# Attention rewritten with 512-wide matmuls over four heads, bank-pair maxima and layouts made by DMA

## The edit

The projection gives q and k of all 16 heads at once, one product each per batch. ScalarE and VectorE split them into a high and a low part, and six DMAs per batch write them into a scratch tensor in DRAM in the layout with three parts per head. Ten DMAs per step read them back: Q and K as they are, and KPAD and QPAD as block diagonals of four heads, so that one 512-wide matmul serves four heads for one pair of 128-row tiles. There are ten such pairs in the triangle, and four of them get a 512-wide mask. VectorE takes the maxima over two PSUM banks at a time. The maxima go as rows through VectorE's transpose and two DMA hops (`move_rows`) into QPAD. One bank (`misc`) serves where `mixp` and `turnp` did. The normalising of x moves from VectorE to ScalarE, all loops are unrolled, and the context matmuls of a step stand in two blocks. The projection of w_q and w_k from the host loses its repeated columns.

```diff
-            QUNITS = [(3, j, 1, 4 * P) for j in range(4)] + [(2, j, 1, 3 * P) for j in range(4)] + \
-                     [(1, 0, 2, 2 * P), (1, 2, 2, 2 * P), (0, 0, 4, P)]
+            PAIRS = [((3, 0), (3, 1)), ((3, 2), (3, 3)), ((2, 0), (2, 1)), ((0, 0), (2, 2)), ((1, 0), (1, 1))]
+            KUNITS = [(kb, qt) for kb in range(TPB) for qt in range(kb, TPB)]
+                        def store_qk(b):
+                            out = QK[:, b % 2]
...
+                            for w in range(2):
+                                sp.wait_ge(hi_ready, 2 * b + w + 1)
+                                for part in ((0, 1), (0, 2))[w]:
+                                    sp.dma_start(out[w, :, part * DK:(part + 1) * DK, :].bitcast(F32),
+                                                 HI[:, w, :].bitcast(F32)).then_inc(qk_out[b % 2], 16)
+                                sp.wait_ge(lo_ready, 2 * b + w + 1)
...
+                        def load_scoret(s):
...
+                            some_wait(sp, scoret_done, (s - 1) * NT)
+                            sp.dma_start(K[:, s % 2, :].bitcast(F32), QK[KW, b % 2, heads, :, :]).then_inc(scoret_in[s % 2], 16)
+                            for j in range(GH):
+                                sp.dma_start(QPAD[j * QR:j * QR + HEAD_ROWS, s % 2, j, :].bitcast(F32),
+                                             QK[QW, b % 2, g * GH + j, 0:HEAD_ROWS, :]).then_inc(scoret_in[s % 2], 16)
+                        def move_rows(s):
+                            sp.wait_ge(rows_ready, s + 1)
+                            sp.dma_start(MAXROWS[s % 2].rearrange("a r c -> (a r) c"), MXT[:, s % 2, :]).then_inc(rows_out[s % 2], 16)
+                            sp.wait_ge(rows_out[s % 2], 16 * (s // 2 + 1))
...
+                                sp.dma_start(QPAD[row:row + 2, s % 2, j, :].bitcast(F32)
+                                             .rearrange("h (q a c) -> h q a c", q=TPB, a=GH),
+                                             by_head[j]).then_inc(scoret_in[s % 2], 16)
...
+                        for s in range(STEPS):
+                            b, g = s // GROUPS, s % GROUPS
+                            if s + 1 < STEPS:
+                                load_scoret(s + 1)
+                                move_rows(s + 1)
+                            if g == 0 and b + 1 < B:
+                                store_qk(b + 1)
+                            if s + 3 < STEPS:
+                                load_score(s + 3)
...
+                        def pair_max(s, p):
+                            dve.wait_ge(score_done, s * NP + p + 1)
...
+                                read = bank.rearrange("p u (j k) -> p j u k", j=GH)
+                                nc.vector.tensor_reduce(out.rearrange("p o j -> p (o j)"), read, axis=AX.XY,
+                                                        op=ALU.max).then_inc(max_done, 1)
...
+                        def unit_score(s, u):
...
+                            last = nc.tensor.matmul(bank, Q[:, s % 2, qt * P:(qt + 1) * P],
+                                                    KPAD[:, s % 2, :, kb * P:(kb + 1) * P], start=True, stop=(qt != kb))
+                            if qt == kb:
+                                last = nc.tensor.matmul(bank, MASK[:, EYE, :], MASK[:, QMASK:QMASK + GH, :],
+                                                        start=False, stop=True)
...
+                        def unit_scoret(s, u):
+                            kb, qt = KUNITS[u]
+                            if u == 0:
+                                pe.wait_ge(scoret_in[s % 2], SCORET_LOADS * (s // 2 + 1))
+                            some_wait(pe, exp_done, s * NT + u - 1)
+                            last = nc.tensor.matmul(scoret[u % 2][:], K[:, s % 2, kb * P:(kb + 1) * P],
+                                                    QPAD[:, s % 2, :, qt * P:(qt + 1) * P], start=True, stop=(qt != kb))
+                            if qt == kb:
+                                last = nc.tensor.matmul(scoret[u % 2][:], MASK[:, EYE, :], MASK[:, KMASK:KMASK + GH, :],
+                                                        start=False, stop=True)
+                            last.then_inc(scoret_done, 1)
...
+                            for u in range(NT):
...
+                                if s > 0 and u == 2:
+                                    weigh(s - 1, (2, 3))
...
+                                    turn_ctx(s - 1)
...
+                                unit_scoret(s, u)
+                                if s + 2 < STEPS:
+                                    unit_score(s + 2, u)
+                                if u == 8:
+                                    weigh(s, (0, 1))
```

More of the change, by code:

```diff
@@ L40 @@
 NEG = -1e30
-EYE, QMASK, KMASK, QROW = 0, 1, 1 + GH, 3 + GH
-MASKS = QROW + TPB
+EYE, QMASK, KMASK = 0, 1, 1 + GH
+MASKS = 1 + 2 * GH
 CONST = {}
 _at = 0
-for _name, _width in (("bias_k", 1), ("pick_q", 1), ("pick_k", 1), ("ident", P), ("before", P), ("ones", P), ("rev", TILES * E), ("newexp", E * TILES),
+for _name, _width in (("ident", P), ("before", P), ("ones", P), ("rev", TILES * E), ("newexp", E * TILES),
                       ("tile0", SLOT_TILES), ("partition", 1), ("iota", P), ("tileno", TILES), ("cos", S), ("sin", S), ("newchunk", S)):
@@ L1134, in attention @@
                 CNT = tile("CNT", [P, S])
[L1135 to L1148, removed]
@@ L1153, in over_steps @@
[L1153 to L1166, removed]
@@ L1169, in attention @@
[L1169 to L1185, removed]
+                score = [ps(f"{n}score{i}", [P, 2, S], F32, c) for i in range(2)]
@@ new lines, in attention @@
+                scoret = [ps(f"{n}scoret{i}", [P, S], F32, c) for i in range(2)]
+                ctxp, misc = (ps(n + s, [P, S], F32, c) for s in ("ctxp", "misc"))
+                QK = nc.dram_tensor("qk_scratch", (2, 2, HA, QR, S), F32).ap()
+                MAXROWS = nc.dram_tensor("max_scratch", (2, GH, QR, QR), F32).ap()
+                names = ("weights_in", "rows_in", "zeros_set", "keys_zeroed", "queries_zeroed", "mask_ready", "xn_ready",
+                         "turned", "z_high", "z_ready", "w_high", "w_ready", "v_done", "v_ready", "qk_done", "hi_ready",
+                         "lo_ready", "score_done", "max_done", "rows_ready", "scoret_done", "exp_done", "ctx_done",
+                         "ctx_ready", "ctx_turned", "cn_ready", "cn_turned", "cnt_ready", "out_done", "x_done", "chain_m",
+                         "chain_c")
@@ new lines, in attention @@
+                (weights_in, rows_in, zeros_set, keys_zeroed, queries_zeroed, mask_ready, xn_ready,
+                 turned, z_high, z_ready, w_high, w_ready, v_done, v_ready, qk_done, hi_ready,
+                 lo_ready, score_done, max_done, rows_ready, scoret_done, exp_done, ctx_done,
+                 ctx_ready, ctx_turned, cn_ready, cn_turned, cnt_ready, out_done, x_done, chain_m,
+                 chain_c) = (sem(n + s) for s in names)
+                qk_out = [sem(f"{n}qk_out{h}") for h in range(2)]
@@ L1188, in attention @@
+                score_in = [sem(f"{n}score_in{h}") for h in range(2)]
+                scoret_in = [sem(f"{n}scoret_in{h}") for h in range(2)]
+                rows_out = [sem(f"{n}rows_out{h}") for h in range(2)]
+                SCORE_LOADS, SCORET_LOADS = 16 * (1 + GH), 16 * (1 + 2 * GH)
                 with nc.Block() as block:
@@ L1197, in _ @@
[L1197 to L1207, removed]
@@ L1208, in _ @@
-                        for g in range(GROUPS):
-                            sp.wait_ge(kpad_in[g], 16 * GH * B)
+                        for w in range(2):
+                            for h in range(2):
+                                sp.dma_start(QK[w, h, :, HEAD_ROWS:QR, :],
+                                             head_rows[w:w + 1].broadcast_to([HA, QR - HEAD_ROWS, S])).then_inc(rows_in, 16)
+                        def store_qk(b):
+                            out = QK[:, b % 2]
+                            if b >= 2:
+                                sp.wait_ge(score_in[1], SCORE_LOADS * ((b - 1) * GROUPS // 2))
+                                sp.wait_ge(scoret_in[1], SCORET_LOADS * ((b - 1) * GROUPS // 2))
+                            for w in range(2):
+                                sp.wait_ge(hi_ready, 2 * b + w + 1)
[3 more added lines that the diff above has]
+                                sp.wait_ge(lo_ready, 2 * b + w + 1)
+                                part = 2 - w
+                                sp.dma_start(out[w, :, part * DK:(part + 1) * DK, :].bitcast(F32),
+                                             LO[:, w, :].bitcast(F32)).then_inc(qk_out[b % 2], 16)
@@ L1211, in _ @@
+                        for h in range(2):
+                            sp.wait_ge(score_in[h], SCORE_LOADS * STEPS // 2)
+                            sp.wait_ge(scoret_in[h], SCORET_LOADS * STEPS // 2)
                     @block.vector
                     def _(dve):
```

(227 more changed lines are left out.)

337 lines of the change are left out of this document (105 added, 232 removed).

## The program it belongs to

```python
qkv = jnp.einsum('bsm,qhdm->qbhsd', layernorm(x), W_qkv)      # B=8, S=512, H=16, dk=8
Q, K, V = (qkv[0], qkv[1], qkv[2])
scores = jnp.einsum('bhqd,bhkd->bhqk', Q, K)
scores = jnp.where(causal_mask, NEG_INF, scores) * (1.0 / np.sqrt(dk))
attn = jax.nn.softmax(scores, axis=-1)
ctx = jnp.einsum('bhqk,bhkd->bhqd', attn, V)
x = x + jnp.einsum('bsf,df->bsd', concat(ctx), W_o)
```

## The kernel as it stood

| | |
|---|---|
| median of 3 runs | 1476.53 us (1475.73 to 1480.86) |
| profiled execution, time / span | 1476.34 / 1474.5 us |
| PE busy, of the span | 1117.8 us (76%) |
| VectorE busy | 975.8 us (66%) |
| ScalarE busy | 559.6 us (38%) |
| GpSimd busy | 414.4 us (28%) |
| DMA | 55.31 MB, mean 38 GB/s |

### One profiled run, no edit

One profiled execution on the slowest core, in us unless ns is written; L12 is line 12 of the kernel. 1 busy time (PEld: TensorE's weight loads), 2 busy tenths in 40 slices (PEclk: granted clock), 3 DMA queues, 4 the chain that ended last, 5 costly groups with the idle time before them and its releaser, 6 DMA issues. The chain is left out here.

```text
span 1474.5 us, 24441 instructions
## 1 busy us (share of the span) xinstructions
PE 1117.8 (76%) x6921; PEld 840.9 (57%) x6953; DVE 975.8 (66%) x2599; ACT 559.6 (38%) x1162; POOL 414.4 (28%) x633
## 2 busy tenths in 40 slices
PE   3239999954666552899999275389999989999675
PEld 3228888842223241688888154256666666666353
DVE  5776555534888767655555487678777767877375
ACT  1203333322444410233333123226665656655442
POOL 0434333227776302433330673501011101100000
PEclk9989999986777755899999688579999999999888
DMA  8101111211000010111111211000000000100001
GB/s 271 51 9 53 47 45 46 43 49 30 27 26 18 0 58 0 40 48 47 44 46 31 52 53 56 18 20 23 22 21 18 22 24 16 27 18 15 6 1 57
DMA packets 54554, 55.31 MB, mean 38 GB/s; under 512 B 9536, under 2 KB 41024, under 8 KB 54464
## 3 DMA queue, kind: packets, MB, share of 16 engines
q1 hardware_dynamic: 45760, 36.33, 8.8%
q0 software_dynamic: 8704, 17.84, 4.8%
HBM read 30.02 MB, written 15.73 MB: 31 GB/s over the span
## 5 line engine op out<-in xcount | busy, mean ns | idle before, releaser
L1380 ACT ACTIVATE a_PT<-a_scoret 128x512 f32<-128x512 f32 x320 | 185.0, 600 | 170.8 <-PE a_scoret L1497 170.8
L510 POOL DMA_INDIRECT m_XB<-xs_scratch,m_TOKEN x144 | 136.6, 949 | 258.5 <-PE m_xp L601 223.3
L1252 DVE CUSTOM_DVE_ANT_0 a_JUNK<-a_score,a_MASK 128x512 bf16<-128x512 f32 (+1 forms) x256 | 152.3, 619 | 59.7 <-PE a_score L1470 59.3
L1470 PE MATMUL a_score<-a_KPAD,a_Q 128*128 128x256 f32 (+3 forms) x512 | 162.9, 382 | 0.8 <-DVE a_RMAX L1252 0.7
L625 PEld LDWEIGHTS m_yp<-W,m_HT 128*128 128x128 f32 x1152 | 150.9, 191 | 14.9 <-issue 1.9
L625 PE MATMUL m_yp<-W,m_HT 128*128 x1152 | 152.3, 275 | 1.1 <-ACT m_Y L578 1.1
L683 POOL DMA_INDIRECT c_GB<-ys_scratch,SLOT x128 | 123.9, 968 | 102.8 <-issue 36.3
L520 DVE TENSOR_TENSOR m_XL<-m_xp,m_XH 128x128 fp32r<-128x128 f32 x144 | 42.1, 292 | 154.4 <-ACT m_XH L572 147.5
L1491 PE MATMUL a_scoret<-a_QM,a_KPAD 128*128 128x384 f32 (+3 forms) x512 | 135.2, 325 | 4.1 <-issue 2.8
L555 DVE TENSOR_TENSOR m_H<-m_up,m_G 128x512 f32<-128x512 f32 x144 | 99.6, 692 | 34.7 <-PE m_up L610 31.8
L578 ACT ACTIVATE m_Y<-m_yp 128x128 f32<-128x128 f32 x144 | 39.9, 277 | 200.7 <-PE m_yp L625 200.7
(11 more groups left out here) (321 smaller groups left out, 2428.3 us busy)
## 6 DMA issues: line engine op xcount, KB each, us to landing
ys_scratch<-m_Y SPq DMA_DIRECT2D x144, 64.0 KB, 1.5
a_KPAD<-a_K SPq DMA_DIRECT2D x128, 64.0 KB, 2.0
W<-in_w_dram SPq DMA_DIRECT2D x2, 2048.0 KB, 12.6
xs_scratch<-m_XN SPq DMA_DIRECT2D x16, 256.0 KB, 2.4
m_XB<-xs_scratch,m_TOKEN POOLq DMA_INDIRECT x144, 2.5
c_GB<-ys_scratch,SLOT POOLq DMA_INDIRECT x128, 2.5
out_dram<-X SPq DMA_DIRECT2D x1, 2048.0 KB, 8.7
CT<-in_consts_dram SPq DMA_DIRECT2D x1, 768.0 KB, 11.0
```

What stands on the lines that cost most here:

```text
L510: nc.gpsimd.indirect_dma_start(XB[:, i % IN, :], None, XS, bass.IndirectOffsetOnAxis(ap=TOKEN[:, i:i + 1], axis=0)).then_inc(rows_in[i % I ...
L1252: nc.vector.tensor_tensor_reduce(JUNK[:, RING[g][k], 0:w], bank[:, 0:w], mask, 1.0, 3 * NEG, ALU.add, ALU.max, RMAX[:, g % 2, qt, j:j + 1] ...
L1380: nc.scalar.activation(weights, scores, ACT.Exp, scale=SCALE).then_inc(exp_done, 1)
L1470: last = nc.tensor.matmul(bank[:, a * w:(a + 1) * w], Q[:, h, g, qt * P:(qt + 1) * P], KPAD[:, h, g * GH + j + a, 0:w], start=(a == 0), st ...
```

## Measured

Run time stayed within half a per cent, up by 0.44%.

| | median, us | range | runs |
|---|---|---|---|
| before | 1476.34 | 1470.86 to 1480.86 | 20 |
| changed | 1483.03 | 1472.7 to 1491.95 | 20 |

The ratio is 1.0044, with an interval of 1.0029 to 1.0059: slower by 0.4%, inside the bound of 0.5%, and 51 us from the 1432 that was forecast.

The account below looks back on a forecast made before the run. TensorE was taken to bound the steady steps, busy 77.5 of 80 us. Saving about 1 us by columns plus 0.4 us of gaps a step gave 32 x 1.4 = 45 us, the start even: 1432 us, range 1400 to 1485.

Parts of the forecast that it names:

- The sum of TensorE's queue: TensorE, each step: some 34 units of 0.24 us become about 30, saving about 1 us, plus 0.4 us from fewer gaps.
- The step that failed: VectorE (7 us maxima, about 2 us other) and ScalarE (ten 600 ns exponentials) fit under 11.5 us; TensorE stays the bound.
- strongest way to a slower kernel: DMA queue: K/QPAD loads, maxima write, read back in sequence; at 4.6 us each, a 14 us step and 1511 us kernel.
- The start is even: Layer start: gain from fewer projections and loss by the trip through DRAM counted as cancelling, no net change.
- within 0.5%: Whole kernel: chance 0.06 that time stays within 0.5%, against 0.80 faster and 0.14 slower by over 0.5%.

## Afterwards

### Why the time stayed where the forecast said 45 us faster

The main cause: the wider matmuls did make the steps shorter, and two waits that the rewrite brought in took it back; of the eight batches of four steps, one comes in six and the other in seven. In one, ScalarE stands in front of the exponentials until GpSimd has finished the layer norm of a later batch. In the other, TensorE stands until loads of Q and KPAD have landed that were issued behind six stores. In the third batch they stop TensorE for 3.6 and 3.4 us, and the granted clock, which falls to 1.2 GHz after each, costs another 1.6 and 1.7 us: 10.3 us. Over the second to the sixth batch the waits are 3.6 and 2.9 us on average, and a granted clock of 0.91, 0.94, 0.97, 0.94 and 0.97 by batch costs 3.1 us of work each: 9.6 us a batch. With the layer norm's statistics taken in the step before and the loads issued ahead of the stores, and nothing else altered, the changed kernel took 1415.84 us instead of 1483.03, and a batch went from 56.64 to 46.95 us (mean of the second to the sixth), 9.7 us.

- The sum of TensorE's queue was right. It said that 512-wide matmuls over four heads, 0.24 us apart, with fewer gaps, bring a step from 12.9 to 11.5 us. Without the two waits 31 steps take 355.3 us, 11.5 each, where they took 397.6, 12.8 each; TensorE is busy 77.5 of 80 us at a granted clock of 1.00. What each part of the new queue (wider matmuls, fewer projections, fewer gaps) gave of this was not measured apart.
- The step that failed is the one that went from the totals to the waits: VectorE and ScalarE fit under 11.5 us, so TensorE stays the bound, with small stalls. The stalls measured 9.6 us a batch with the clock that they cost, where the wider matmuls were to gain 5.6. Totals say nothing of where in a step a wait falls. The rewrite moved the normalising of x from VectorE to ScalarE and set it three of ten units from the end of a step, in front of exponentials. GpSimd's chain of 25 small instructions that feeds it began 6.6 us earlier, in the same step, and ScalarE stood for 5.1 us. The order of the program was in the diff, and the length of GpSimd's chain could be had from the trace of before: 6.5 us in a step (1121.61 to 1128.15), and VectorE took up its result only 1.1 us later (1129.27), so there was little room to begin with. With the statistics in the step before alone the kernel took 1454.57 us, and the third step of a batch 10.1 us instead of 15.3.
- The prediction's strongest way to a slower kernel named the right queue and the wrong fault. It said that load, write and read back of one step's chain, three times 4.6 us, could take 14 us under the traffic, and it set out from 2.41 us for four copies; that row is the time in which SyncE issued them, not their transfer. The chain had room: with both waits gone it runs under steps of 11.7 us at 109 to 118 GB/s. What TensorE waited for was the next load behind six stores, issued in that order by one engine. With the loads put ahead of the stores, and the same bytes, the kernel took 1450.19 us and the second step of a batch, from the second batch on, 12.7 us instead of 15.2 to 18.7.
- "The start is even" was off by 16.3 us, toward faster. The fewer projections were set against the trip through DRAM, but what bound the start before was VectorE standing behind GpSimd's fill of a large tile: 14.33 us for four instructions that took 1.11 us in a later batch. The kernel before with only these four moved to ScalarE took 1463.59 us instead of 1477.01. The changed kernel also fills a smaller tile first (4,096 columns in 3.51 us instead of 16,384 in 13.75).
- So the measured time is close to the old one by accident: in the profiled executions the steps lost 23.9 us and the start gained 16.3.
- The range ended at 1485 and the chance given to "within 0.5%" was 0.06, for an outcome of 1483: it held the time, but as an edge case, with no mechanism behind it. The falling clock was in no term. While it is down, two 512-wide matmuls start 0.42 us apart instead of 0.23 (at 1090.10 and 1090.52 us of the changed kernel), and over five batches it added 3.1 us a batch to waits of 6.5, about half as much again; of the twelve such waits between 980 and 1340 us nine were followed by a lower clock and three were not.

The Trainium skill describes the start's loss: SBUF — State Buffer, section "Who interferes with whom", says that VectorE's `tensor_scalar`, which can run in a mode that uses two ports, then contends with GpSimd for one shared pair of ports, and that whichever issues first holds the pair for its whole instruction while the other stands still. The same section of the Trainium skill says that a VectorE instruction with two inputs in SBUF does not contend with a GpSimd instruction that only writes SBUF. The traces agree on both: 14.33 us beside a fill of 13.75 against 1.11 without one for the four `tensor_scalar`, and 1.36 us beside the fill against 1.34 without it for a `tensor_tensor` that reads two SBUF tiles.

### What to carry to other kernels

When work moves to another engine, put it on that engine's program order and ask what stands behind it and when its input is ready: here one late input of 5.1 us on ScalarE stopped ready exponentials behind it, and then TensorE. The same goes for a DMA queue: what is needed next goes ahead of what is needed a step later. When a large gain in one place leaves the time as it was, cut the steps by their length first: steps of nearly the same work that take 12, 13, 15 and 18 us say where to look.

### What the runs showed of the hardware

Issuing a DMA takes SyncE time that adds up: 0.34 to 0.41 us for a plain one of 24 or 128 rows, 0.61 us for one that stores into the layout by heads, and 2.54 us for the four that read the maxima back. The fifteen DMAs of a step are some 7 us of SyncE in a step of 11.7, and the stores 3.7 us more in one step of four. Right behind the stores an issue takes longer still: 0.95 us for the load of Q, which takes 0.36 elsewhere. So the order of issue matters even though DMA was busy only 30 to 40% of the steps on average; that average hides the burst of stores and loads, where it was busy for 0.90 of 4 us. These are four rows of issues, in the changed kernel:

```profile
1071.81 0.34 SPq L1184 DMA_DIRECT2D a_K<-qk_scratch  x1
1072.19 1.61 SPq L1186 DMA_DIRECT2D a_QPAD<-qk_scratch  x4
1074.58 0.34 SPq L1191 DMA_DIRECT2D max_scratch<-a_MXT  x1
1076.69 2.54 SPq L1196 DMA_DIRECT2D a_QPAD<-max_scratch  x4
```
